# A fused attention and feed-forward layer: fp32 products taken as three fp32r passes, and another order in the first slot

### What is the reference?

```python
x = x + layernorm(attn(layernorm(x)))
x = x + layernorm(ffn(layernorm(x)))        # weights rounded to a 4-bit grid, gelu between

def attn(h):                                 # 16 heads
    q_mid = rmsnorm(h @ q_a_w.T, q_a_ln_w);  q = q_mid @ q_b_w.T         # 192 wide, then 128 + 64 per head
    kv_lora, k_pe = split(h @ kv_a_w.T);     kv = rmsnorm(kv_lora, kv_a_ln_w) @ kv_b_w.T
    main = softmax(concat(q_nope, rope(q_pe)) @ concat(k_nope, rope(k_pe)).T * 192 ** -0.5) @ v
    main_out = main @ o_w.T
    pq, pk, pv = h @ sp_q_w.T, h @ sp_k_w.T, h @ sp_v_w.T                # 16 pattern heads of 16
    pattern_out = (softmax(pq @ pk.T * 0.25) @ pv) @ sp_o_w.T
    g = softmax(h @ gate_w.T + gate_b)
    return g[0] * main_out + g[1] * pattern_out
```

### Which lines change?

In the prologue the transposed input, projection weights and pattern weights are written as a high part (ScalarE) and a low part (VectorE) in place of one fp32 copy; half of the `proj1` copies go from VectorE to ScalarE, and the separate split of the input on ScalarE and GpSimd goes. `proj1`, `spqk`, `sk` and `sv` become three fp32r passes for each fp32 product. In the first slot the tile order, the order of loads and stores, and the two parts of the query and key stacks change, and the loads of `o_w`, the value weights and `sp_o_w` are each waited for on their own.

```diff
     jobs += [("proj1", t) for t in range(4)] + [("kpT", 0, 0), ("kpT", 0, 1)] + [("proj1", t) for t in range(4, NT)]
-    jobs += [("kpT", 1, 0), ("spqk", 1, 0), ("spqk", 1, 1), ("kpT", 1, 1), ("spqk", 0, 0), ("spT", 2)]
-    jobs += [("pe0T", 0), ("pe1T", 0), ("lat0", 0), ("lat1", 0), ("cT", 0), ("qm0T", 0), ("qm1T", 0)]
+    jobs += [("kpT", 1, 0), ("spqk", 1, 0), ("spqk", 1, 1), ("kpT", 1, 1), ("spqk", 0, 0)]
+    jobs += [("pe0T", 0), ("pe1T", 0), ("lat0", 0), ("spT", 2), ("lat1", 0), ("cT", 0), ("qm0T", 0), ("qm1T", 0)]
     jobs += [("pe0T", 1), ("pe1T", 1), ("lat0", 1), ("lat1", 1), ("cT", 1), ("qm0T", 1), ("qm1T", 1)]
     index = {j: n for n, j in enumerate(jobs)}
 
-    split = ("spqk", "cT", "qm0T", "qm1T")
-    act_jobs = [("w1T", 0), ("w1T", 1), ("xT", 0, 0), ("xT", 1, 0), ("spT", 0), ("xT", 1, 1), ("spT", 1), ("kpT", 0, 1),
-                ("spT", 2), ("pe1T", 0), ("lat1", 0), ("pe0T", 1), ("pe1T", 1), ("lat1", 1)]
+    split = ("w1T", "xT", "spT", "spqk", "cT", "qm0T", "qm1T")
+    act_jobs = [("proj1", t) for t in range(1, NT, 2)]
+    act_jobs += [("kpT", 0, 1), ("pe1T", 0), ("lat1", 0), ("pe0T", 1), ("pe1T", 1), ("lat1", 1)]
     by_act = [j in act_jobs for j in jobs]
 
     with ExitStack() as ctx:
@@ -75,7 +75,8 @@
         wk = sb("wk", [P, H, LAT])
         wall.append(sb("wall1", [P, 4, 6, P]))
         m1 = sb("m1", [P, NT, W1])
-        w1T = sb("w1T", [P, NK, W1])
+        w1h = sb("w1h", [P, NK, W1], F32R)
+        w1l = sb("w1l", [P, NK, W1], F32R)
...
-        ident, cpair, gates, xT, wst = g["ident"], g["cpair"], g["gates"], g["ctx67"], g["wst"]
-        spT = pattern_weights(g)
+        ident, cpair, gates, wst = g["ident"], g["cpair"], g["gates"], g["wst"]
+        xh, xl = g["xh"], g["xl"]
+        sph, spl = pattern_weights(g)
...
-                if q == 0:
-                    evacuated(pool, index[("xT", 1, 1)])
-                pool.wait_ge(xh_ready, q + 1)
-                pool.tensor_tensor(g["xl"][:, q, :], xT[:, q, :], g["xh"][:, q, :].bitcast(F32),
-                                   ALU.subtract).then_inc(xl_ready, 1)
...
+            def passes(out, pairs):
+                for n, (w, x) in enumerate(pairs):
+                    mm = pe.matmul(out, w, x, start=(n == 0), stop=(n == len(pairs) - 1))
+                return mm
...
                 elif kind == "proj1":
                     t = slice(job[1] * P, (job[1] + 1) * P)
                     evacuated(pe, index[("xT", 1, job[1] // 4)])
-                    for k in range(NK):
-                        mm = pe.matmul(out[:, 0:W1], xT[:, k, t], w1T[:, k, :], start=(k == 0), stop=(k == NK - 1))
-                    mm.then_inc(pe_job, 1)
+                    passes(out[:, 0:W1], [pair for k in range(NK) for pair in (
+                        (xh[:, k, t], w1h[:, k, :]), (xh[:, k, t], w1l[:, k, :]), (xl[:, k, t], w1h[:, k, :]))]).then_inc(pe_job, 1)
...
-                    for k in range(NK):
-                        mm = pe.matmul(out[:, :], spT[w][:, k, 0:P], xT[:, k, half_of(h)],
-                                       start=(k == 0), stop=(k == NK - 1))
-                    mm.then_inc(pe_job, 1)
+                    passes(out[:, :], [pair for k in range(NK) for pair in (
+                        (sph[w][:, k, 0:P], xh[:, k, half_of(h)]), (spl[w][:, k, 0:P], xh[:, k, half_of(h)]),
+                        (sph[w][:, k, 0:P], xl[:, k, half_of(h)]))]).then_inc(pe_job, 1)
...
+        def hi_lo_of(n):
+
+            job = jobs[n]
+            kind, out = job[0], bank[n % 8][:, :]
+            if kind == "w1T":
+                return w1h[:, job[1], :], w1l[:, job[1], :], out[:, 0:W1]
+            if kind == "xT":
+                return xh[:, job[1], half_of(job[2])], xl[:, job[1], half_of(job[2])], out
+            if kind == "spT":
+                return tuple(t[job[1]].rearrange("p k n -> p (k n)") for t in (sph, spl)) + (out,)
+            if kind == "spqk":
+                return sp_stage(job) + (out,)
+            half = half_of(job[1])
+            if kind == "qm1T":
+                return g["qm1"][:, half], g["qm1"][64:P, half], out
+            return tuple(g[t][:, half] for t in (("kyh", "kyl") if kind == "cT" else ("qm0h", "qm0l"))) + (out,)
...
-                    act.activation(hi_of(job), bank[n % 8][:, :], ACT.Copy).then_inc(hi_ready, 1)
+                    hi, _, src = hi_lo_of(n)
+                    act.activation(hi, src, ACT.Copy).then_inc(hi_ready, 1)
...
-                if job in (("proj1", 3), ("proj1", 7)):
-                    k = job[1] // 4
-                    evacuated(act, index[("xT", k, 1)])
-                    act.activation(g["xh"][:, k, :], xT[:, k, :], ACT.Copy).then_inc(xh_ready, 1)
...
-                    src, hi = bank[n % 8], hi_of(job)
+                    hi, lo, src = hi_lo_of(n)
                     if kind == "qm1T":
-                        dve.tensor_tensor(hi[64:P, :], src[64:P, :], hi[64:P, :].bitcast(F32),
-                                          ALU.subtract).then_inc(ev_dve, 1)
-                    else:
-                        lo = (sp_stage(job)[1] if kind == "spqk" else
-                              g["kyl" if kind == "cT" else "qm0l"][:, half_of(job[1])])
-                        dve.tensor_tensor(lo, src[:, :], hi.bitcast(F32), ALU.subtract).then_inc(ev_dve, 1)
+                        hi, src = hi[64:P, :], src[64:P, :]
+                    dve.tensor_tensor(lo, src, hi.bitcast(F32), ALU.subtract).then_inc(ev_dve, 1)
...
-    flat = [g["kxl_f"][:, 1, 0:HALF], g["kxl_f"][:, 1, HALF:S], g["kxh_f"][:, 1, 0:HALF]]
-    return [t.rearrange("p (k n) -> p k n", n=HID) for t in flat]
+    hi = [g["kxl"][:, 1, 0:HALF], g["kxl"][:, 1, HALF:S], g["kxh"][:, 1, 0:HALF]]
+    lo = [g["work"][:, 0, 0:HALF], g["work"][:, 0, HALF:S], g["work"][:, 1, 0:HALF]]
+    return tuple([t.rearrange("p (k n) -> p k n", n=HID) for t in some] for some in (hi, lo))
...
-    [("pm", 7), ("oT", 0), ("pm", 8)],
-    [("pm", 9), ("sk", 3), ("pm", 10)],
-    [("P", 1), ("mm", 0), ("sk", 4)],
-    [("oT", 1), ("mm", 1), ("mm", 2)],
-    [("mm", 3), ("sv", 3), ("pm", 11)],
-    [("oT", 2), ("pm", 12), ("oT", 3), ("mm", 4)],
-    [("oT", 4), ("mm", 5), ("oT", 5)],
-    [("pm", 13), ("oT", 6), ("mm", 6), ("oT", 7)],
-    [("mm", 7), ("oT", 8), ("pm", 14)],
-    [("pm", 15), ("vo", 0), ("vo", 1)],
-    [("mm", 8), ("vo", 2), ("vo", 3)],
+    [("pm", 7), ("sk", 3), ("pm", 8)],
+    [("oT", 0), ("pm", 9), ("oT", 1)],
+    [("P", 1), ("pm", 10), ("oT", 2)],
+    [("mm", 0), ("sk", 4), ("mm", 1)],
+    [("pm", 11), ("oT", 3), ("sv", 3)],
+    [("mm", 2), ("oT", 4), ("pm", 12)],
+    [("mm", 3), ("oT", 5), ("pm", 13)],
+    [("mm", 4), ("oT", 6), ("pm", 14)],
+    [("mm", 5), ("oT", 7), ("pm", 15)],
+    [("mm", 6), ("oT", 8), ("mm", 7)],
+    [("vo", 0), ("vo", 1), ("mm", 8), ("vo", 2), ("vo", 3)],
...
             def first_slot():
                 sp.wait_ge(done["sp_stored"], 96)
+                sp.wait_ge(done["pe_job"], done["index"][("proj1", NT - 1)] + 1)
+                load_stacks(0, (0,))
                 sp.wait_ge(done["pe_job"], done["index"][("pe1T", 1)] + 1)
-                load_stacks(0)
+                load_stacks(0, (1,))
                 turn(0, ORDER[0])
                 turn(0, ORDER[1])
                 sp.wait_ge(done["w_stored"], 16)
@@ -721,16 +722,16 @@
                 sp.dma_start(o_nat, a["o_w"].rearrange("(m p) n -> p m n", p=P)).then_inc(ow_in, 16)
                 sp.wait_ge(done["pe_job"], done["last"] + 1)
                 sp.dma_start(wv, a["kv_b_w"].rearrange("(h d) l -> d h l", d=NOPE + DV)[NOPE:NOPE + DV]
-                             ).then_inc(ow_in, 16)
+                             ).then_inc(wv_in, 16)
                 done["store_weights"](sp, 1)
+                turn(0, ORDER[2])
+                for i in range(3):
+                    store_pattern(i)
+                load_weights(1)
+                store_pattern(3)
                 for m in range(2):
                     sp.dma_start(spo_nat[m], a["sp_o_w"][m * P:(m + 1) * P, :]).then_inc(spo_in, 16)
                 load_minus_one(0)
-                load_weights(1)
-                for i in range(3):
-                    store_pattern(i)
-                turn(0, ORDER[2])
-                store_pattern(3)
                 turn(0, ORDER[3])
                 store_pattern(4)
                 x_emptied(sp, 0, ("sv", 3))
@@ -740,8 +741,8 @@
                 sp.wait_ge(vstored, 64)
                 load_vp(0)
                 load_minus_one(1)
+                pattern_rows(0)
                 main_rows(0, 0)
-                pattern_rows(0)
...
                 elif kind == "sk":
                     w, m, h = SK[i]
-                    mm = passes(out[:, 0, :], [(spT[w][:, k, m * P:(m + 1) * P], xT[:, k, half_of(h)])
-                                               for k in range(NK)])
+                    xh, xl = (g[n][:, :, half_of(h)] for n in ("xh", "xl"))
```

(29 more changed lines are left out.)

### What does the profiler show before the change?

One profiled execution on the slowest core, in us unless ns is written; L12 is line 12 of the kernel. 1 busy time (PEld: TensorE's weight loads), 2 busy tenths in 40 slices (PEclk: granted clock), 3 DMA queues, 4 the chain that ended last, 5 costly groups with the idle time before them and its releaser, 6 DMA issues. The chain is left out here.

```text
span 800.3 us, 13750 instructions
## 1 busy us (share of the span) xinstructions
PE 762.1 (95%) x5408; PEld 473.7 (59%) x5408; DVE 580.2 (72%) x669; ACT 393.4 (49%) x497; POOL 438.6 (55%) x279
## 2 busy tenths in 40 slices
PE   6998889999999999999999999999999999989995
PEld 5765555655565555656655665565656554438874
DVE  4876645766679767857776779677857799996647
ACT  3642444545455555555545455555555454541352
POOL 1452138563856395549544954694478446382433
PEclk9998999999999999999999999999999999999998
DMA  9786571016200730164026202620342413331001
GB/s 241 290 241 232 116 149 27 1 41 133 67 2 15 146 93 2 30 134 119 1 70 123 61 1 56 119 81 2 74 92 78 129 42 98 109 99 35 1 1 53
DMA packets 97796, 68.13 MB, mean 85 GB/s; under 512 B 66434, under 2 KB 76228, under 8 KB 97476
## 3 DMA queue, kind: packets, MB, share of 16 engines
q1 hardware_dynamic: 97732, 67.25, 33.2%
HBM read 41.23 MB, written 17.04 MB: 73 GB/s over the span
## 5 line engine op out<-in xcount | busy, mean ns | idle before, releaser
L1010 POOL TENSOR_TENSOR acc<-acc,em 128x1024 f32<-128x1024 f32 x96 | 237.2, 2471 | 55.1 <-ACT em L1067 52.2
L1147 DVE TENSOR_REDUCE m2p<-xb 128x2 f32<-128x1024 f32 x128 | 156.2, 1223 | 76.1 <-PE xb L1312 76.1
L1155 DVE TENSOR_REDUCE m<-xb 128x2 f32<-128x1024 f32 x128 | 155.8, 1218 | 52.8 <-PE xb L1312 52.5
L1058 ACT ACTIVATE ep<-xb 128x1024 f32<-128x1024 f32 x128 | 131.3, 1025 | 119.0 <-PE xb L1312 119.0
L1067 ACT ACTIVATE em<-xb 128x1024 f32<-128x1024 f32 x128 | 131.1, 1024 | 91.4 <-PE xb L1312 86.3
L1348 PE MATMUL pvm<-em,cpair 128*32 128x512 f32 x1024 | 137.7, 610 | 0.0
L973 POOL TENSOR_TENSOR rot<-rot,sin 128x512 f32<-128x512 f32 x32 | 41.1, 1285 | 129.2 <-DMA rot<-raw 129.2
L1312 PEld LDWEIGHTS xb<-pq,pk 49*128 49x128 f32 x256 | 24.0, 184 | 108.5 <-issue 99.3
L1010 POOL TENSOR_TENSOR acc<-em 128x1024 f32<-128x1024 f32 x16 | 38.6, 2415 | 76.3 <-PE xb L1456 67.1
L1359 PE MATMUL pvp<-ep,vp 128*32 128x512 f32 x512 | 67.5, 599 | 0.0
L1312 PE MATMUL xb<-pq,pk 49*128 49x512 f32 x256 | 64.5, 500 | 1.3 <-issue 1.3
(11 more groups left out here) (259 smaller groups left out, 1280.7 us busy)
## 6 DMA issues: line engine op xcount, KB each, us to landing
rot<-raw SPq DMA_DIRECT2D x128, 64.0 KB, 2.3
pk<-spqk_d SPq DMA_DIRECT2D x48, 128.0 KB, 4.2
sums<-rec_d SPq DMA_DIRECT2D x32, 128.0 KB, 2.9
ctx_d<-ctxr SPq DMA_DIRECT2D x14, 256.0 KB, 2.0
pq<-spqk_d SPq DMA_DIRECT2D x48, 64.0 KB, 2.3
wraw<-wst_d SPq DMA_DIRECT2D x7, 384.0 KB, 5.8
em<-in_o_w SPq DMA_DIRECT2D x1, 2048.0 KB, 7.9
vp<-vp_d SPq DMA_DIRECT2D x8, 256.0 KB, 5.0
```

Of the source, the lines that this page charges most:

```text
L1010: pool.tensor_tensor(acc[:, :, :], before, em[:, j:j + 2, :], ALU.add).then_inc(added, 1)
L1058: act.activation(ep[:, j:j + 2, :], src[:, :, :], ACT.Exp, scale=PAT_SCALE).then_inc(ep_ready, 1)
L1147: dve.tensor_reduce(m2p[:, 2 * tp:2 * tp + 2, t, kt], src[:, :, :], AX, ALU.max).then_inc(x_dve, 1)
L1155: dve.tensor_reduce(m2[:, q, :, t, kt], src[:, :, :], AX, ALU.max).then_inc(x_dve, 1)
```

### How long did it take before?

| what | value |
|---|---|
| median of three runs | 800.24 us |
| the profiled execution: its own time, and its span | 802.13 us, 800.3 us |
| TensorE busy, matmuls | 762.1 us (95%) |
| VectorE, ScalarE, GpSimd busy | 580.2, 393.4, 438.6 us |
| granted TensorE clock, mean | 0.983 of full speed |
| prologue's last matmul, first slot's last matmul | about 40.7 us, about 96.6 us |
| one row-maximum pass on VectorE | 1,223 ns |
| one subtraction of 128x512 on VectorE, one copy of 128x258 | 0.69 us, 0.43 us |

### What did the forecast say?

TensorE was taken to bound the kernel up to the end of the first slot. Products 7, load wait 1.9 and clock 2, less 2 for VectorE, made about 9 us: 791 us, range 785.5 to 797.

### What happened to the run time?

The edit hardly moved the run time (-0.41%).

The changed kernel takes 797.97 us (median of 12 runs, 794.95 to 802.95) against 800.43 us for the kernel before, run beside it. The ratio is 0.9959 with a 95% interval of 0.9943 to 0.9974: about 3.3 us faster, where 9 us were forecast. The profiled execution took 798.77 us, its span is 797.0 us.

A forecast was written before the change was run, and what follows sets the result against it.

The forecast's parts named there:

- 7 us of shorter products: Prologue and first slot: three fp32r passes replacing fp32 in `sk`, `spqk`, `sv`, `proj1` save 7 of a possible 8 us.
- 1.9 us of a load wait: First slot: the first `oT` waits 1.93 us for `sp_o_w` though it needs only `o_w`; separate waits save 1.9 us.
- 2 us of low clock behind it: First slot, behind the `sp_o_w` wait: matmuls that ran at half clock regain about 2 us more.
- 2 us for VectorE: Late prologue and denser end of first slot: added low parts and row maxima on VectorE take 2 us off the gain.
- slower case: Added VectorE work on the chain, short passes gaining nothing, a new key-stack or `o_w` wait: about 803 us; chance 0.03.
- Nearly every matmul follows the last without a wait, so what is saved is saved from the total: Up to the end of the first slot: TensorE bounds the kernel, and each slot starts when the one before ends.
- The products of 512 columns (`spqk`, `sk`): Ten products of `sk` and six of `spqk` gain 0.22 us each, 3.5 us.
- The short ones: `sv` and `proj1`, 16 fp32 matmuls each, 8.0 and 7.5 us: 48 half-width passes take about 5.5 us, gaining 4.5 us.

### Why was the forecast wrong?

The forecast was 9 us (791 us, range 785.5 to 797): 7 us of shorter products, 1.9 us of a load wait and 2 us of low clock behind it, less 2 us for VectorE. The measured gain is about 3.3 us, 797.97 us. The direction was right, the size was not.

**The main cause** is a wait that the change itself makes, and that the sum put at nothing; the forecast named a new wait for the key stacks only in its slower case. The low part of the pattern value weights, one of the nine new subtractions on VectorE, is moved behind the second normalisation in VectorE's order, and still stands ahead of a job that the store of the head weights waits for. It ends at 35.85 us, the store goes out at 35.92 us, and the loads of the query and key stacks, behind it on the same queue, land so late that the first pattern maximum waits 3.01 us, where it waited 0.16 us before. TensorE also waits 0.99 us in the prologue. With this one transpose put back in its earlier place, the wait for the stack was 0.43 us, the one in the prologue was gone, the first scores of the second slot came 4.15 us earlier in the trace, and the kernel was 0.67% faster than before the change instead of 0.41%. That is some 2 us by the ratios, 2.8 by the medians, of the 5.7 us that the forecast missed. The intervals (0.9911 to 0.9955 and 0.9943 to 0.9974) touch, so this size is not sharp; the wait and its going are plain in the traces. The rest of the 5.7 us is, as an estimate from the traces told below, 2.1 us of products that were sized too large, and some 1.5 us of wait and clock that were not won, after the 2 us given back.

**"Nearly every matmul follows the last without a wait, so what is saved is saved from the total": this step failed.** Up to the first scores of the second slot the products became about 4.9 us shorter, and those scores came 0.6 us earlier. TensorE was busy, but loads and VectorE stood close behind it. With the three-pass split alone (and the transpose early) the gain was 0.26%, and the wait for `sp_o_w` grew from 1.93 to 4.69 us: shorter products brought TensorE sooner to a load that came only 0.9 us sooner. With the new order alone the gain was 0.16%, not clear of zero: the wait for `sp_o_w` went, but TensorE waited 5.5 us in all up to those scores, against 5.6 us before, and 5.0 us of it were now waits for VectorE. Only together, with the transpose early, were split and order worth 0.67%, some 5.4 us. There TensorE's waits (5.8 us) and the loss to the clock were as before the change, so the shorter products largely came through, and the forecast's gain from the wait and the clock did not.

Behind the loads stand the row maxima on VectorE, 1.22 us each and 25 of them in the first slot: taking each over half its keys made the changed kernel another 3.5 us faster (by the ratios), and the kernel before the change 5.4 us faster (3.7 to 7.1). VectorE's maxima thus cost time before anything was shortened, while the forecast made them a limit only behind the change. How much of the 5.4 us lies in the slot stays open, as in the one trace the slot was 1.8 us shorter. The Trainium skill, in "Perfetto Trace Analysis", says under "Identifying the Most-Contended Engine" that the busy share of matmuls is not a good measure of how close TensorE is to its best rate, and under "Optimization Strategy" that the most-contended engine can change over time. The trace agrees: TensorE shows 95% over the span of the changed kernel, and yet from 81.1 to 90.3 us VectorE's maxima follow each other without a gap and TensorE waits for them four times, 0.19 to 0.27 us each.

**The products, forecast at 7 us, gave about 4.9: this term was sized too large.** From start to start, `proj1` fell from 7.2 to 5.9 us, `spqk` from 5.2 to 4.3, a `sv` tile at full clock from 1.92 to 1.62 (four of them), two `sk` tiles in a row from 3.59 to 2.88, and a single one from about 1.87 to 1.59 (three). The start of a `sv` tile and of the tile behind it, first before the change and then after:

```profile
48.90 2.00 PE L1304 MATMUL xb<-kxh_f,work_f 128*128 128x256 f32 x8
50.82 0.85 PE L1312 MATMUL xb<-pk,pq 48*128 48x512 f32 x4
```

```profile
78.62 0.39 PE L1305 MATMUL xb<-kxh,xh 128*128 128x256 f32 x1 [0.48 <-DVE m L1156]
...
80.24 0.63 PE L1313 MATMUL xb<-kxh,qxh 64*128 64x512 f32 x2
```

The products of 512 columns (`spqk`, `sk`) gave 2.4 of the 3.5 us that I gave them: 0.14 to 0.18 us each instead of 0.22, as every group takes longer to open and to end than its passes alone. The short ones gave 2.5 us instead of up to 4.5: I had taken the cost before from the busy sums, 8.0 and 7.5 us, which count overlaps twice, and each group opens with a pass of 0.2 us instead of 0.12. The Trainium skill, in "FP8 and Floating Point Precision" under "TensorE Precision Notes", has a true fp32 product as four passes through the array. The trace agrees: a `sv` matmul took 0.48 us before, four times the 0.12 us of a pass.

**The 1.9 us wait for `sp_o_w` went as forecast, the 2 us of low clock did not.** The shortfall of the granted clock over 40 to 100 us, each 10 us times what is missing to full, was 3.5 us before and 5.1 us after. After the change the slowest stretch, 50 to 60 us at 0.73, comes right behind the 3.01 us wait for the key stack, which ends at 49.50 us. With the transpose back in its place the shortfall was 3.4 us, spread over 60 to 90 us. With the new order alone it was 1.7 us, but another 1.7 us followed from 100 to 120 us, where the kernel before had lost 1.1 us. So the slow stretches mostly moved. That they moved because other waits remained is argued from this, not shown.

**The 2 us given back was too little.** I saw VectorE's load late in the prologue but took most of the new work to fall early, where there is room. Eight of the nine low parts do, from 11 to 17 us; the ninth made the loss.

The account nearly closes for the traces. Up to the first scores of the second slot, TensorE's products are about 4.9 us shorter, its waits grew from 5.6 to 8.9 us, and the clock's shortfall from 3.5 to 5.1 us: -4.9 + 3.3 + 1.6 = 0.0 us. Measured are 97.31 against 97.93 us, -0.6 us; most of that lies in the prologue, where four groups of transposes among the products took some 0.7 us less. With the transpose put back the same sum is -4.9 + 0.2 - 0.1 = -4.8 us, and measured are 93.16 against 97.93 us, also -4.8 us. These are sums over one trace each, good to some 0.6 us. The rest of the 3.3 us between the two spans lies behind that point. About 1.6 us of it comes early in the second slot: the same pattern score starts at 123.51 us before and at 121.28 us after, a lead of 2.2 us, the kernel before having run at a clock of 0.89 between 110 and 120 us, the changed one at 1.00. Whether that belongs to the change or to these two executions was not tested, and neither was an order of the sync queue that loads the stacks ahead of the store.

### What carries over to other kernels?

When a job's result now has to pass one more engine before it counts as done, look at who waits on that engine's count: a store or load in a fixed queue that waits for "everything up to here" takes over the delay, and hands it to every transfer behind it. A TensorE that shows no idle time is not proof that its time counts; ask, for each load and each buffer reader close behind it, how many microseconds of lead it has, and count at most that much as saved. Do not count on getting back the time lost to a low clock behind one wait before you know which other waits are left in the stage: here 2 us were counted on, and the loss stood behind another wait of 3.01 us instead.

### What did the runs show of the hardware?

An fp32r pass of 256 or 258 columns takes 0.12 us from start to start, about half of the 0.23 us of 512 columns, with a weight load for nearly each pass (69 matmuls and 70 weight loads from 10 to 20 us of the changed kernel); so short passes did hide most of their weight loads. In the eight traces the sync engine took 3.63 to 5.32 us to issue six stack loads of 64 KB behind the weights store of 1.1 MB, and 2.75 to 4.13 us for the six of 128 KB that follow, so the time to issue did not go by the size of the load. Halving a row maximum from 1,024 to 512 elements per partition took it from 1.22 to 0.69 us on VectorE.
